# Half-strip GELUs, GpSimd sums, an unused ring place and the first loads moved in a spectral transformer block

### What does this kernel compute?

```python
x_dct = DCT over W, then over H, of group_norm(x)            # (b, c, h, w)
# attention branch, on 8x8 blocks of x_dct, 4 heads of 16 channels
q = l2norm(split(x_tri @ Wq)); k = l2norm(split(x_tri @ Wk)); v = split(x_tri @ Wv)
attn = softmax(einsum('bnhdm,bnhem->bnhde', q, k) * rescale)  # 16x16 per block and head
x_low = (attn @ v) @ proj_w + proj_b
# convolution branch
h1 = gelu(conv1x1(x_dct, c1a_w))
h1 = gelu(depthwise3x3(h1, c1b_w))
x_conv = h1 + x_dct
x_high = gelu(conv1x1(x_conv, c2_w)) + x_conv
x_out = coef * x_low + (1 - coef) * x_high + x_dct
return x + IDCT over W, then over H, of x_out
```

### What does the change do?

In the mix phase the second half-strip's `conv_gelu` moves from the end of ScalarE's period to the place behind the first transposed tile, and the first half's from behind the first q-and-k tiles to the place ahead of the fifth first-convolution GELU. GpSimd takes its two `add_x` and the `add_p` of strip n-2 in other places among its squares. The ninth tap of the second half goes ahead of the norms on VectorE. The spare place of the ring goes from behind `c2` to ahead of `v`. At the start of the phase, SyncE loads the first rows ahead of the tables, GpSimd issues the large weights, ScalarE the DCT table and the small weights, and the waits for them are split.

```diff
--- before.py
+++ after.py
@@ -50,9 +50,9 @@
         ("r", 2), ("r", 3), ("c1", 2), ("c1", 3), ("c1", 4),
         ("qk", 0), ("qk", 1), ("c2", 2), ("qk", 2), ("qk", 3), ("c2", 3), ("qk", 4), ("qk", 5), ("qk", 6), ("qk", 7),
         ("t", 0), ("t", 1), ("t", 2), ("t", 3), ("idct", 0), ("idct", 1), ("idct", 2), ("idct", 3),
-        ("v", 0), ("v", 1), ("v", 2), ("v", 3), ("c2", 0), ("c2", 1)]
+        ("unused", 0), ("v", 0), ("v", 1), ("v", 2), ("v", 3), ("c2", 0), ("c2", 1)]
 LAG = {"dct": 0, "c1": 0, "qk": 0, "v": 0, "r": 1, ("c2", 0): 1, ("c2", 1): 1, ("c2", 2): 2, ("c2", 3): 2,
-       "t": 3, "idct": 3}
+       "t": 3, "idct": 3, "unused": 2 * LAST}
 RING_LAG = [LAG[tile] if tile in LAG else LAG[tile[0]] for tile in RING]
 RING_POS = {tile: n for n, tile in enumerate(RING)}
 RING_BANKS = 3
@@ -319,9 +319,11 @@
         zt = sb("zt", [P, 2, K, P])
         out = sb("out", [P, 2, 2, K, C])
 
+        dct_loaded = sem("dct_loaded")
         consts_loaded = sem("consts_loaded")
         wts_zeroed = sem("wts_zeroed")
         weights_loaded = sem("weights_loaded")
+        small_loaded = sem("small_loaded")
         h1_zeroed = sem("h1_zeroed")
         y_loaded = sem("y_loaded")
         coef_loaded = sem("coef_loaded")
@@ -355,8 +357,8 @@
         z_step = sem("z_step")
         z_stored = sem("z_stored")
 
-        CONSTS = 8
-        WEIGHTS = 2 * (3 + 2 + 1 + 2 + HEADS)
+        CONSTS = 7
+        WEIGHTS, SMALL = 2 * (3 + 2 + 1), 2 * (2 + HEADS)
 
         tiles_in = [sum(0 <= m - lag < LAST for m in range(n) for lag in RING_LAG) for n in range(LAST + 3)]
 
@@ -409,23 +411,6 @@
         with nc.Block() as block:
             @block.sync
             def _(sp):
-                for dst, src in ((ident, w["ident"]), (block_ones, w["block_ones"]), (ones16, w["ones16"]),
-                                 (eye16, w["eye16"]), (side, w["side"]), (head_side, w["head_side"]), 
-                                 (dct_w, w["dct_w"]), (idct_w, w["idct_w"])):
-                    sp.dma_start(dst[:], src).then_inc(consts_loaded, 16)
-                sp.wait_ge(wts_zeroed, 1)
-                for half in range(2):
-                    r = slice(half * C, (half + 1) * C)
-                    for i, name in enumerate(("c1a", "c2", "wv")):
-                        sp.dma_start(wts[r, i, r], w[name]).then_inc(weights_loaded, 16)
-                    for i, name in enumerate(("wq", "wk")):
-                        sp.dma_start(wqk[r, i, :], w[name]).then_inc(weights_loaded, 16)
-                    sp.dma_start(wp[r, :], w["proj"]).then_inc(weights_loaded, 16)
-                    sp.dma_start(tap_w[r, :], w["taps"]).then_inc(weights_loaded, 16)
-                    sp.dma_start(bias[r, :], w["proj_b"].rearrange("(c n) -> c n", n=1)).then_inc(weights_loaded, 16)
-                    for h in range(HEADS):
-                        sp.dma_start(rescale[half * C + h * DH:half * C + (h + 1) * DH, :],
-                                     w["rescale"][h:h + 1].partition_broadcast(DH)).then_inc(weights_loaded, 16)
                 z_view = z_dram.rearrange("b q (g h) n c -> b q g n h c", g=2)
 
                 def strip_of(n, ahead):
@@ -468,6 +453,9 @@
                         store_z(n)
 
                 load_y(0, 0)
+                for dst, src in ((idct_w, w["idct_w"]), (ident, w["ident"]), (ones16, w["ones16"]), (eye16, w["eye16"]),
+                                 (head_side, w["head_side"])):
+                    sp.dma_start(dst[:], src).then_inc(consts_loaded, 16)
                 for n in range(LAST + 3):
                     period(n)
                 sp.wait_ge(z_stored, LAST * 64)
@@ -475,6 +463,14 @@
             @block.gpsimd
             def _(pool):
                 nc.gpsimd.memset(wts[:], 0.0).then_inc(wts_zeroed, 1)
+                pool.wait_ge(wts_zeroed, 1)
+                for half in range(2):
+                    r = slice(half * C, (half + 1) * C)
+                    for i, name in enumerate(("c1a", "c2", "wv")):
+                        pool.dma_start(wts[r, i, r], w[name]).then_inc(weights_loaded, 16)
+                    for i, name in enumerate(("wq", "wk")):
+                        pool.dma_start(wqk[r, i, :], w[name]).then_inc(weights_loaded, 16)
+                    pool.dma_start(wp[r, :], w["proj"]).then_inc(weights_loaded, 16)
 
                 def add_x(n, i):
 
@@ -516,15 +512,20 @@
 
                 def period(n):
                     if live(n, 0):
-                        for j in range(4):
-                            square(n, j)
-                        spread_rk(n)
+                        square(n, 0)
+                        square(n, 1)
                     if live(n, 2):
                         add_p(n, 1, 2)
+                    if live(n, 0):
+                        square(n, 2)
+                        square(n, 3)
                     if live(n, 1):
                         add_x(n, 0)
+                    if live(n, 0):
+                        spread_rk(n)
+                    if live(n, 1):
+                        add_x(n, 1)
                         add_p(n, 0, 1)
-                        add_x(n, 1)
                     if live(n, 2):
                         pool.wait_ge(coef_loaded, (n - 2) // B * 32 + 32)
                         for q in range(4):
@@ -535,8 +536,17 @@
 
             @block.scalar
             def _(act):
+                act.dma_start(dct_w[:], w["dct_w"]).then_inc(dct_loaded, 16)
+                act.dma_start(block_ones[:], w["block_ones"]).then_inc(consts_loaded, 16)
+                act.dma_start(side[:], w["side"]).then_inc(consts_loaded, 16)
+                for half in range(2):
+                    r = slice(half * C, (half + 1) * C)
+                    act.dma_start(tap_w[r, :], w["taps"]).then_inc(small_loaded, 16)
+                    act.dma_start(bias[r, :], w["proj_b"].rearrange("(c n) -> c n", n=1)).then_inc(small_loaded, 16)
+                    for h in range(HEADS):
+                        act.dma_start(rescale[half * C + h * DH:half * C + (h + 1) * DH, :],
+                                      w["rescale"][h:h + 1].partition_broadcast(DH)).then_inc(small_loaded, 16)
                 act.wait_ge(h1_zeroed, 2)
-                act.wait_ge(h1_zeroed, 3)
 
                 def empty(n, out_ap, in_ap, func, *tile):
                     act.wait_ge(ring_full, tile_done(n, *tile))
@@ -600,6 +610,8 @@
                 def left_scores(n):
                     if not live(n, 0):
                         return
+                    if n == 0:
+                        act.wait_ge(h1_zeroed, 3)
                     wait(act, s_full, n, 1, 1)
                     nc.scalar.activation(left_s[:], scores[:, :, 0:DH], ACT.Identity, scale=side_scale[:, 0:1]
                                          ).then_inc(left_s_ready, 1)
@@ -648,15 +660,16 @@
                     rows_out(n, 3)
                     first_conv(n, 2)
                     first_conv(n, 3)
+                    conv_gelu(n, 0)
                     first_conv(n, 4)
                     q_and_k(n, 0)
-                    conv_gelu(n, 0)
                     c2(n, 2, 2)
                     q_and_k(n, 1)
                     c2(n, 3, 2)
                     q_and_k(n, 2)
                     q_and_k(n, 3)
                     turn(n, 0)
+                    conv_gelu(n, 1)
                     turn(n, 1)
                     root(n)
                     turn(n, 2)
@@ -671,7 +684,6 @@
                         values(n, j)
                     c2(n, 0, 1)
                     c2(n, 1, 1)
-                    conv_gelu(n, 1)
 
                 periods(period)
 
@@ -680,7 +692,7 @@
                 for tile in h1:
                     nc.vector.memset(tile[:], 0.0).then_inc(h1_zeroed, 1)
                 dve.wait_ge(consts_loaded, CONSTS * 16)
-                dve.wait_ge(weights_loaded, WEIGHTS * 16)
+                dve.wait_ge(small_loaded, SMALL * 16)
                 nc.vector.tensor_scalar(side_scale[:], side[:], rescale[:, 0:1], None, ALU.mult).then_inc(h1_zeroed, 1)
                 dve.wait_ge(h1_zeroed, 3)
 
@@ -761,14 +773,11 @@
                     if conv:
                         for t in range(TAPS):
                             tap(n, 0, t)
-                        for t in range(8):
+                        for t in range(TAPS):
                             tap(n, 1, t)
                     if attn:
                         bound_norm(n)
                         invert_norm(n)
-                    if conv:
-                        tap(n, 1, 8)
-                    if attn:
                         pack_scores(n)
                         shift_logits(n)
                     if low:
@@ -784,8 +793,7 @@
 
             @block.tensor
             def _(pe):
-                pe.wait_ge(consts_loaded, CONSTS * 16)
-                pe.wait_ge(weights_loaded, WEIGHTS * 16)
+                pe.wait_ge(dct_loaded, 16)
```

(3 more changed lines are left out.)

### What did one profiled run look like?

One profiled execution on the slowest core, in us unless ns is written; L12 is line 12 of the kernel. 1 busy time (PEld: TensorE's weight loads), 2 busy tenths in 40 slices (PEclk: granted clock), 3 DMA queues, 4 the chain that ended last, 5 costly groups with the idle time before them and its releaser, 6 DMA issues. The chain is left out here.

```text
span 4101.2 us, 120304 instructions
## 1 busy us (share of the span) xinstructions
PE 3558.2 (87%) x53552; PEld 2201.8 (54%) x53552; DVE 2845.5 (69%) x3190; ACT 2160.5 (53%) x3470; POOL 1614.5 (39%) x1157
## 2 busy tenths in 40 slices
PE   4899868889898888998888988988989898599998
PEld 2444435666566665665666666655666566333333
DVE  6676427777777777767777776767777777456666
ACT  0111125666666666666666666666666666333332
POOL 1000002555555555555555555555555565500000
PEclk9999977999999999989999999989899999799999
DMA  7787431222223223222222222222222221199999
GB/s 275 255 305 259 153 104 38 61 59 51 67 50 70 59 59 70 50 59 59 62 64 52 67 55 67 49 59 59 68 59 52 69 61 46 45 391 404 404 404 361
DMA packets 764316, 512.58 MB, mean 125 GB/s; under 512 B 612144, under 2 KB 614320, under 8 KB 761776
## 3 DMA queue, kind: packets, MB, share of 16 engines
q1 hardware_dynamic: 711600, 370.89, 30.6%
q0 software_dynamic: 17408, 67.11, 4.8%
q10 hardware_dynamic: 34816, 67.12, 4.2%
HBM read 303.19 MB, written 201.85 MB: 123 GB/s over the span
## 5 line engine op out<-in xcount | busy, mean ns | idle before, releaser
L693 DVE SCALAR_TENSOR_TENSOR psum<-m_h,m_tap_w,psum 128x1024 f32<-128x1024 f32 x1024 | 1315.5, 1285 | 33.8
L492 POOL TENSOR_TENSOR m_hi<-m_hi,m_xc 128x1024 f32<-128x1024 f32 x128 | 301.5, 2356 | 586.3 <-ACT m_hi L543 586.3
L809 PE MATMUL psum<-m_dct_w,m_y_st 128*128 128x128 f32 x2560 | 331.9, 287 | 230.5 <-ACT m_xd L543 121.7
L1055 PE MATMUL psum<-i_z_sb,i_idct_h 128*128 128x512 f32 x1024 | 456.4, 600 | 57.7 <-DMA i_z_sb<-z_dram 57.7
L498 POOL TENSOR_TENSOR m_sq<-m_qk 128x512 f32<-128x512 f32 x256 | 266.0, 1039 | 602.2 <-ACT m_qk L573 602.2
L809 PEld LDWEIGHTS psum<-m_dct_w,m_y_st 128*128 128x128 f32 x2560 | 308.0, 198 | 294.3 <-issue 160.8
L267 PE MATMUL psum<-f_x_sb,f_dct_s 128*128 128x512 f32 x1024 | 450.4, 603 | 0.0
L697 DVE TENSOR_SCALAR psum<-m_h,m_tap_w 128x1024 f32<-128x1024 f32 x128 | 164.8, 1287 | 371.9 <-ACT m_xc L586 371.9
L573 ACT ACTIVATE m_qk<-psum 128x512 f32<-128x512 f32 x512 | 307.8, 601 | 188.8 <-PE psum L830 188.8
L830 PEld LDWEIGHTS psum<-m_wqk,m_xd 64*128 64x128 f32 x4096 | 268.1, 198 | 208.2 <-ACT m_qk L573 138.5
L1055 PEld LDWEIGHTS psum<-i_z_sb,i_idct_h 128*128 128x128 f32 x1024 | 190.4, 190 | 323.6 <-issue 321.0
(11 more groups left out here) (83 smaller groups left out, 5410.6 us busy)
## 6 DMA issues: line engine op xcount, KB each, us to landing
m_y_st<-y_dram SPq DMA_DIRECT2D x256, 320.0 KB, 4.6
f_x_sb<-x POOLq DMA_DIRECT2D x64, 1024.0 KB, 9.2
y_dram<-f_y_sb SPq DMA_DIRECT2D x128, 512.0 KB, 5.0
z_dram<-m_out SPq DMA_DIRECT2D x256, 256.0 KB, 3.8
i_z_sb<-z_dram SPq DMA_DIRECT2D x256, 256.0 KB, 10.5
i_x_sb<-x SPq DMA_DIRECT2D x128, 512.0 KB, 12.8
result<-i_o_sb ACTq DMA_DIRECT2D x128, 512.0 KB, 7.6
m_coef<-coef SPq DMA_DIRECT2D x32, 512.0 KB, 6.3
```

The lines of the kernel that those rows point to most:

```text
L492: nc.gpsimd.tensor_tensor(part, part, xc[:, rows], ALU.add).then_inc(u_done, 1)
L693: nc.vector.scalar_tensor_tensor(out=conv_acc, in0=rows, scalar=tap_w[:, t:t + 1], in1=conv_acc, op0=ALU.mult, op1=ALU.add).then_inc(tap_s ...
L809: last = nc.tensor.matmul(bank[:, m * W + q:(m + 1) * W:2], y_st[:, q, row].rearrange("p g c -> p (g c)"), dct_w[:, q, :], start=True, sto ...
L1055: last = nc.tensor.matmul(psum[:, 2 * (n % 4) + q, :], idct_h[:, k, m * P:(m + 1) * P], z_sb[:, slot, k, q, :], start=(k == 0), stop=(k == 1))
```

### How long did it take before?

| | |
|---|---|
| median of 3 runs | 4105.1 us (4100.31 to 4105.36) |
| the profiled execution's own time | 4103.01 us |
| its span | 4101.2 us |
| TensorE matmul busy | 3558.2 us (87%) |
| VectorE busy | 2845.5 us (69%) |
| ScalarE busy | 2160.5 us (53%) |
| GpSimd busy | 1614.5 us (39%) |

### What did the forecast say?

The prediction took TensorE to bound the middle phase. From 4105 us it took 143 us (2.24 x 64) for the middle phase and 12 us for the phase's start, giving 3950 us, range 3880 to 4045.

### Faster or slower?

New time over old: 1.0072, so slower.

| | before | after |
|---|---|---|
| median | 4101.4 us (4085.8 to 4113.2, 20 runs) | 4133.5 us (4107.7 to 4151.2, 20 runs) |
| ratio, 95% interval | | 1.0072 (1.0053 to 1.0091) |
| span of the profiled execution | 4101.2 us | 4113.5 us |
| TensorE matmul busy in it | 3558.2 us | 3718.3 us |
| the rest of that span | 543.0 us | 395.2 us |

The account below looks back on a forecast made before the run.

Parts of the forecast that it names:

- The wait at the DCT: TensorE's largest recorded wait in the middle phase, 139.2 us over 43 periods, 3.24 us each; the change was to remove it.
- the sum that ends late: GpSimd's sum of x ends 4.87 us after the second half-strip GELU begins; ScalarE's overwrite of xd waits, 144.4 us.
- the place of the ring: At the DCT, 54.9 us: the first DCT bank waits for the last C2 GELU, as the unused place falls after it.
- the 207: Middle phase: removing 3.24 us of DCT wait in each of 64 periods was put at 207 us, before losses.
- The start of the phase: Row loads issued at 576.14 us, DCT begun at 582.91; the changed loading was counted as 12 us gained.
- The pause at the half-strip GELU: First half-strip GELU, needing nine taps, makes ScalarE stand 1.75 us; 1.0 us per period counted as lost.
- the difference of two chains: ScalarE's front gets 3.24 us shorter, the taps only 1.03 us earlier; less 0.46 us, 1.75 us of standing.
- the case for slower: Both GELUs wait for taps, TensorE pauses in two new places, more half clock: about 4140 us; slower 0.04.

### Why was the prediction wrong?

The forecast was a gain of 155 us, to 3950 us; the kernel took 4133.5 us, 0.7% more than before. The main cause is TensorE's clock: the granted clock in the middle phase fell from 0.93 to 0.87, so that the same 53,552 matmuls took 3718.3 instead of 3558.2 us, 160.1 us more, and this ate the 147.8 us of standing that the change removed. What lowered the clock is in the main a new pause of 1.90 us in each period, ahead of the third C2 tile: the early half-strip GELU holds ScalarE until nine taps are done, and so holds up the PSUM bank that TensorE needs next. With this pause alone filled by redundant matmuls the clock was 0.97 and the time 3905.6 us.

- **The wait at the DCT goes: right.** It was put at 3.24 us a period, from the sum that ends late and from the place of the ring. It went from 139.2 to 12.4 us in 43 periods, or (139.2 - 12.4) / 43 x 64 = 189 us of the 207.
- **The start of the phase: right in kind, too small.** Loading the first rows ahead of the tables was put at 12 us; the first DCT begins 17.2 us earlier. (The 17 us that the forecast counts from the start of the block reach to the issue of the row loads at 576.14 us; the block's first load was issued at 558.33, so the DCT at 582.91 came 24.6 us behind it.)
- **The pause at the half-strip GELU: seen, its length on ScalarE nearly right, its length on TensorE mis-sized.** ScalarE was to stand 1.75 us by the difference of two chains; it stood 1.57, and TensorE 1.90. That 1.0 us of it would reach TensorE was a guess and too low by 0.9 us, some 58 us over 64 periods.
- **That the standing agreed is luck.** 155 us less were forecast and 147.8 us measured in the profiled execution, but not by the forecast's terms. Over 2,000 us of the middle phase TensorE stood 94.3 us less (busy for 1789.92, then 1884.26 us), and the two waits that the forecast priced give 139.2 - 12.4 - 81.6 = 45.2 us of it. The other 49.1 us, or some 73 us over 64 periods, went at places that it did not count, the wait ahead of the q-and-k tiles (30.6 to 16.0 us) among them; for a part the trace shows no releaser.
- **The failed step: the pause was priced at its length.** The sum took 1.0 us a period off the gain for the new pause and put its effect on the clock at nothing, where the matmuls' own time rose by 160.1 us, 2.5 us a period. The clock stood only in the case for slower, about 4140 us from two new pauses and more time at half clock, with a chance of 0.04; that case is nearly what happened, with one new pause and not two. In one period of the changed kernel TensorE runs at full clock up to the pause and then 13.4 us at 0.50, the lower of its two levels (1.2 GHz); such a stretch, of 6 to 14 us, follows the pause in 28 of 43 periods. With the pause filled by doing 32 matmuls of the first q-and-k tiles over again each period, the kernel took 3905.6 us at a clock of 0.97, 228 us less for 2,048 more matmuls. With a pause of 1.7 us put into the kernel before, at the same place, the clock fell from 0.93 to 0.89 and the time rose to 4258.4 us, 138.2 us of it in matmuls that took longer.
- **It is the clock and not the amount of standing.** With only the early GELU put back the kernel took 3997.7 us, and its profiled execution stood as long as that of the changed kernel (394.3 and 395.2 us), since other pauses came up; the matmuls took 124.4 us less, out of the 160.1 us that they had become longer, and that is all but 0.9 us of the difference between the two profiled executions.
- **What the change is worth without its clock cost is known only roughly.** The kernel before with its DCT pause filled took 4080.0 us (clock 0.96), the changed one with its pause filled 3905.6 us (0.97). Of the 165.1 us between their profiled executions 118.1 us are less standing and 47.0 us less matmul time, the latter for 1,024 more matmuls; so the two are not at quite equal clocks, and the 174 us between the medians do not confirm the forecast's 155. What the forecast left out is that this kernel pays for where TensorE stands, and not only for how long.

The Trainium skill, "TensorE: Matmul & The Clock Gate", section "A second HAM failure mode: psum-queue depth-cycling", tells of another kernel, in bf16, that cycles through PSUM banks in each iteration: TensorE idles briefly but often between groups of matmuls, and its clock swings between half and full rate. The trace agrees: 1.91 us of standing at a bank of the ring, then 0.50 for 13.4 us.

What stays open is why the same pause lets the clock fall in one period and not in the next. With the last inverse-DCT tile of each period done three times and the pause as it was (1.89 us), the clock was 0.91, the time 4146.1 us, and a stretch at a lower clock followed directly on the pause in 13 of 43 periods instead of 28; I had expected 0.90 or less and 4,250 us. So what TensorE does elsewhere in the period counts too, and how was not found. Other lengths of the pause at this place were not tried.

### What carries over to other kernels?

Where TensorE sets the pace, read the granted clock in the stretch behind each wait, before and after a change: compare matmul busy time for an equal count of matmuls; a rise there, with a lower granted clock, is what the clock costs. Price a new wait of TensorE by what the clock does behind it, not by its length alone; taking 2.95 us of waits a period from one place and putting 1.90 us at another made this kernel 0.7% slower. When moving work earlier on an engine that runs in order, check that its inputs are ready there by the new timing, since one early GELU here held up a bank that another engine needed.

### What did the runs show of the hardware?

Redundant matmuls that filled a pause made this kernel faster: 55,600 matmuls took 3584.6 us where 53,552 had taken 3718.3, and the time fell from 4133.5 to 3905.6 us.

The same pause was cheap in one period and dear in another. Two periods of the changed kernel, each from one `row_max` of VectorE to the next, in both of which TensorE stands 1.9 us at the third C2 tile:

```profile
1944.52:1987.65 43.13, 40.42 (x807) 27.60 (x805) 33.76 (x33) 30.49 (x51) 24.57 (x17) 0.96 0.36 82
2035.66:2084.46 48.80, 46.15 (x804) 32.06 (x803) 33.76 (x34) 30.10 (x50) 24.55 (x17) 0.79 0.21 51
```

VectorE, ScalarE and GpSimd are busy for about as long in both; TensorE takes 5.73 us longer for its matmuls at 0.79 than at 0.96, and the period is 5.67 us longer.
